# Expert results added into a table in memory by the scatter itself, and the table copied to the output

## The chip, the core and the metric

One core of one Trainium2 chip runs the whole program in a single launch. The metric is device time in microseconds. The core has five engines with instruction streams of their own (TensorE for products, VectorE and ScalarE for element work, GpSimd, which also issues indirect DMAs, and SyncE, which issues plain DMAs), and they meet through semaphores. The profile calls them PE, DVE, ACT, POOL and SP.

## The reference

Two blocks work on 1024 tokens (2 sequences of 512) of width 256. Block 0 is a gated linear attention with its MLP, beside a ternary feed-forward. Block 1 is an attention with rotary angles, beside a second attention that is followed by a mixture of 8 experts, 2 for each token. Only the end of block 1 matters here:

```
xn = _layernorm(x, axis=-1)
x = x + _L1_attn_ref(xn, ...) + _L1_ffn_ref(xn, ...)
# inside _L1_ffn_ref, after its attention:
residual = x
xn = _rmsnorm(x, w_ln2)
# top 2 of 8 experts, softmax weights cw[t, e]
y = einsum('ehi,eti->eth', Wd, silu(hg) * hu)      # each expert's output for each token
return residual + einsum('eth,te->th', y, cw)
```

So each output row is one residual row (everything but the experts) plus two weighted expert rows.

## The kernel before

The kernel sorts (token, choice) pairs by expert into blocks of 128 rows. There are 16 blocks' worth of pairs and up to 7 more for the remainders, so `BLOCKS` is 23; unused rows of a block carry a spare row number. A sorted row (`ROW` = 258 values) holds the token's 256 normed values, its weight (column 256) and the row to which the result goes (column 257). GpSimd puts the rows into `sorted_rows` in memory with 16 indirect DMAs ("put", eight for each choice, L2204). SyncE loads them back in three parts, `rows` (blocks 0 to 7), `xga` (8 to 18) and `xgc` (19 to 22), at L729, and streams the experts' weights into `wall`, eight loads of 1.5 MB (L722).

The blocks then run one after the other. For a block TensorE turns its rows (L1051), multiplies gate and up weights (L782, split into high and low parts), turns the hidden values (L776) and multiplies the down weights (L782). VectorE multiplies the result by the row's weight into one of four buffers `ys` (L2040), after a wait that the buffer's former scatter has landed. GpSimd scatters the 128 rows of 1 KB to `results` in memory (L2212), each pair to a row of its own: first choices to rows 0 to 1023, second choices to 1024 to 2047, unused ones beyond. Nothing is added there, so scatters don't wait for one another.

When all 23 scatters have landed (SyncE's wait at L745), SyncE loads the two halves of `results` into `yt` by eight DMAs of 256 KB (L749). VectorE adds them to the residual rows `X`, two adds for each of four parts (L2049, L2050), and SyncE stores each part to `out` (L754). `X` itself is complete once VectorE has added the last product of the attention's output (L1789).

The order of the work is a list written out by hand (`ORDER`): each engine walks it and issues what is its own, in order. SyncE's DMAs are issued in program order on one queue, GpSimd's on another.

Of the kernel before, what the change touches and what calls it, by code (L numbers as in the profile page):

```python
# [22 lines left out]
F32 = mybir.dt.float32  # L23
# [83 lines left out]
def build(nc, orders, w_pack, t_pack, c_pack, r_pack, e_pack, vec_pack, bias_pack, x_in, out):  # L107
    from contextlib import ExitStack
    ctx = ExitStack()
    with ctx:  # L110
# [131 lines left out]
                     for n in ns] + [("xgc", [BLOCKS - XGA - NT, ROW], F32)], xt_at)  # L242
        assert o <= mlp_at
        moe.update(m)
        m, _ = plan([("yt", [2, NT, D], F32)], region + 4608)
        moe.update(m)
        m, _ = plan([("ys", [NYS, D], F32)], xa_at)
        moe.update(m)
        m, _ = plan([("A3h", [KC, CH], F32R), ("A3l", [KC, CH], F32R)], region + 4608)
# [40 lines left out]

        banks = [ctx.enter_context(nc.psum_tensor(f"bank{i}", [P, CH], F32)) for i in range(8)]
        pieces = nc.dram_tensor("pieces", [4, 4, 3, P, CH], BF16).ap()
        results = nc.dram_tensor("results", [(2 * NT + BLOCKS) * P, D], F32).ap()
        sorted_rows = nc.dram_tensor("sorted_rows", [BLOCKS * P, ROW], F32).ap()


# [11 lines left out]
        s_put = [sem("first_choice_rows_put"), sem("second_choice_rows_put")]  # L308
        s_wb = [sem(f"expert_weights{i}_loaded") for i in range(NE)]
        s_xg = [sem(f"sorted_rows{i}_loaded") for i in range(len(XG_PARTS))]  # L310
        s_res = [sem(f"block_result{i}_put") for i in range(NYS)]
        s_yt = [sem(f"results{i}_loaded") for i in range(NT // 2)]
        dve_chain = tally("dve_chain")
        act_chain = tally("act_chain")
        pool_chain = tally("pool_chain")
# [55 lines left out]
        bhid = tally("block_hidden")  # L371
        bht = tally("block_hidden_turned")
        by = tally("block_result")
        summed = tally("output_summed")


        units = [("ff", c) for c in range(NC)] + [("sw", c) for c in range(NC)]
# [206 lines left out]
                ORDER.append(("bw", i + 1, 1))  # L584
            ORDER += [("dn", i - 1), ("ht", i)]
        ORDER.append(("dn", BLOCKS - 1))
        ORDER += [("sum", h) for h in range(NT // 2)]

        def spare(c, i):

# [46 lines left out]
        def _(sp):  # L637
# [102 lines left out]
            sp.wait_ge(*w_split.upto(len(JOBS) - 1))  # L740
            sp.wait_ge(*mm.upto(("wout", 3, 1)))
            sorted_part(1)
            sorted_part(2)
            for i in range(NYS):
                sp.wait_ge(s_res[i], 16 * ((BLOCKS - 1 - i) // NYS + 1))  # L745
            for h in range(NT // 2):
                for j in range(2):
                    r0 = (j * NT + 2 * h) * P
                    sp.dma_start(moe["yt"][:, j, 2 * h:2 * h + 2, :], results[r0:r0 + 2 * P, :].rearrange("(t p) d -> p t d", p=P))\  # L749
                        .then_inc(s_yt[h], 16)  # L750
            for h in range(NT // 2):
                sp.wait_ge(*summed.upto(h))
                c, t0 = h // 2, h % 2 * 2 * P
                sp.dma_start(out[c, t0:t0 + 2 * P, :].rearrange("(t p) d -> p t d", p=P), X[:, 2 * h:2 * h + 2, :])\  # L754
                    .then_inc(s_out, 16)
            sp.wait_ge(s_out, 16 * (NT // 2))


        @block.tensor
# [702 lines left out]
        def _(dve):  # L1462
# [417 lines left out]
            for it in ORDER:  # L1880
# [82 lines left out]
                elif op == "qk":  # L1963
                    if tile(it[1])[0] == 0:
                        qk_rows(it[1])
                    if it[1] % 2 == 1:
                        v_rows(it[1])
                elif op == "feat":
                    part_rest(it[1])
                elif op == "s":  # L1970
                    maxima(it[1])
                elif op == "mxp":
                    max_parts(it[1])
                elif op == "ott":
                    att_rows(it[1])
                elif op == "at":
                    _, n, k = it
                    xh, xl, cs, _t0 = turned(n)
                    low(xl[:, k, cs], side(n == 3, k), xh[:, k, cs], ("at", n, k))
                elif op == "wout":  # L1980
                    out_rows(it[1], it[2])
                elif op == "xm":
                    c = it[1]
                    if it[2] == 0:
                        for pr in range(2):
                            dve.wait_ge(*dproj.upto(("wout", c, pr)))
                        stats(XA, c)
                    elif it[2] in (1, 2):
                        rms_factors(it[2])
                    else:  # L1990
                        ln2_rows(c)
                elif op == "mt":
                    _, c, k = it
                    cs = slice(c * CH, (c + 1) * CH)
                    low(XTl[:, k, cs], 7, XTh[:, k, cs], ("mt", 1, c, k))
                elif op == "lgt":
                    router_top(it[1])
                elif op == "rt":
                    (router_index, router_weights)[it[2]](it[1])
                elif op == "place":  # L2000
                    place_rows()
                elif op == "owner":
                    place_owners()
                elif op == "gu":

                    i = it[1]
                    dve.wait_ge(*mm.upto(("gu", i, 1)))
                    dve.wait_ge(*bgate.upto(i))
                    if i >= 2:
                        dve.wait_ge(*mm.upto(("ht", i - 2)))  # L2010
                    nc.vector.tensor_tensor(moe["bhm"][:, i % 2, :], moe["bsg"][:, i % 2, :], banks[2 + i % 2][:], ALU.mult)\
                        .then_inc(*bhid.tick(i))
                elif op == "bx":

                    i = it[1]
                    dve.wait_ge(*bxh.upto(i))
                    if i >= 2:
                        dve.wait_ge(*mm.upto(("gu", i - 2, 1)))
                    nc.vector.tensor_tensor(moe["xl"][:, i % 2], banks[rows_bank(i)][:, 0:D].rearrange("p (k n) -> p k n", k=KC),
                                            moe["xh"][:, i % 2].bitcast(F32), ALU.subtract).then_inc(*bxl.tick(i))  # L2020
                elif op == "bw":

                    _, i, half = it
                    if half == 0:
                        if i == 0:
                            dve.wait_ge(*placed.upto("owner"))
                        place = dve.value_load(L1["place_i"][0:1, i:i + 1], min_val=0, max_val=(NE - 1) * EW)
                        dve.wait_ge(s_wb[min(i, NE - 1)], 16)
                    dve.wait_ge(*wsh.upto((i, half)))
                    if i == 1 and half == 1:  # L2030
                        dve.wait_ge(*mm.upto(("wout", 3, 1)))
                    nc.vector.tensor_tensor(weight_part("l", i, half), wall[:, bass.ds(place + half * KC * EI, KC * EI)],  # L2032
                                            weight_part("h", i, half).bitcast(F32), ALU.subtract).then_inc(*wsl.tick((i, half)))
                elif op == "dn":

                    i = it[1]
                    dve.wait_ge(*mm.upto(("dn", i)))
                    if i >= NYS:
                        dve.wait_ge(s_res[i % NYS], 16 * (i // NYS))
                    nc.vector.tensor_scalar(moe["ys"][:, i % NYS, :], banks[5 + 2 * (i % 2)][:, 0:D],  # L2040
                                            block_rows_of(i)[:, D:D + 1], None, ALU.mult).then_inc(*by.tick(i))
                elif op == "sum":

                    h = it[1]
                    x = X[:, 2 * h:2 * h + 2, :]
                    for pr in range(2):
                        dve.wait_ge(*dproj.upto(("wout", 2 + h // 2, pr)))
                    dve.wait_ge(s_yt[h], 32)
                    link(nc.vector.tensor_tensor(x, x, moe["yt"][:, 0, 2 * h:2 * h + 2, :], ALU.add))  # L2049
                    nc.vector.tensor_tensor(x, x, moe["yt"][:, 1, 2 * h:2 * h + 2, :], ALU.add).then_inc(*summed.tick(h))  # L2050


        @block.gpsimd
        def _(pool):
# [74 lines left out]
            for it in ORDER:  # L2129
# [32 lines left out]
                elif op == "ones":  # L2162

                    pool.wait_ge(*y.upto(SWS[-1]))
                    for a in range(2):
# [3 lines left out]
                    nc.gpsimd.memset(L1["blank"][:], 0.0).then_inc(*blank_set.tick("zero"))  # L2169
                    nc.gpsimd.memset(L1["spare"][:], 0.0).then_inc(*blank_set.tick("shares"))  # L2170
                    pool.wait_ge(*blank_set.upto("shares"))
                    nc.gpsimd.iota(L1["spare"][:, :, 1].bitcast(I32), [[P, BLOCKS]], base=2 * NT * P, channel_multiplier=1)\
                        .then_inc(*blank_set.tick("rows"))
                    nc.gpsimd.iota(rows[:, :, D + 1].bitcast(I32), [[P, NT]], base=0, channel_multiplier=1)\
                        .then_inc(*blank_set.tick("tokens"))
# [13 lines left out]
                elif op == "put":  # L2189
# [5 lines left out]
                    if j == 1:  # L2195
# [1 line left out]
                        nc.gpsimd.tensor_scalar(rows[:, :, D], L1["share"][:, 1, :], 1.0, 0.0, ALU.mult, ALU.add)\  # L2197
                            .then_inc(*blank_set.tick("share"))
                        pool.wait_ge(*blank_set.upto("share"))
                        nc.gpsimd.iota(rows[:, :, D + 1].bitcast(I32), [[P, NT]], base=NT * P, channel_multiplier=1)\  # L2200
                            .then_inc(*blank_set.tick("second"))
                        pool.wait_ge(*blank_set.upto("second"))
                    for g in range(NT):
                        nc.gpsimd.indirect_dma_start(  # L2204
                            sorted_rows, bass.IndirectOffsetOnAxis(ap=L1["slot_i"][:, j, g:g + 1], axis=0), rows[:, g, :], None,
# [1 line left out]
                elif op == "dn":  # L2207

                    i = it[1]
                    pool.wait_ge(*by.upto(i))  # L2210
                    pool.wait_ge(s_xg[rows_part(i)], 16)
                    nc.gpsimd.indirect_dma_start(  # L2212
                        results, bass.IndirectOffsetOnAxis(ap=block_rows_of(i)[:, D + 1:D + 2].bitcast(U32), axis=0),
                        moe["ys"][:, i % NYS, :], None, bounds_check=(2 * NT + BLOCKS) * P - 1, oob_is_err=True).then_inc(s_res[i % NYS], 16)


def pack_inputs(inp):
# [91 lines left out]
```

## Time and profile before

| | us |
|---|---|
| median of 3 runs (lowest to highest) | 747.32 (744.15 to 748.09) |
| the profiled execution | 744.26 |
| its span, from first to last instruction | 741.0 |
| PE busy / DVE busy / ACT busy / POOL busy | 572.8 / 520.0 / 313.5 / 228.3 |

The times of the profile are microseconds from the start of the span. A chain of waits is the list of what each step waited for, followed back from the last instruction. Granted clock is the TensorE clock as a share of its full speed. DMA share is the mean busy share of the core's 16 DMA engines.

### The profile page before, as it was taken

Reading aid. Unit: us, or ns where it says so; the run is one execution under the profiler, and the core shown is the slowest. Engines: PE = TensorE matmul, PEld = TensorE weight load, DVE = VectorE, ACT = ScalarE, POOL = GpSimd, SP = SyncE. Lnnn points to the kernel's source line nnn. Section 1 sums busy time; section 2 is a strip of 40 time slices with the busy share of each in tenths; the row PEclk is TensorE's granted clock in tenths of the full one; section 3 lists DMA queues with packets and bytes.
Section 4 is the critical chain, followed back from the end, with each engine's and each line's share of the span. In section 5 each row is a group of like instructions: output and inputs, shape, how many; then the busy total and the mean of one; then the engine's idle time right before and its main releaser. Section 6 shows DMA issues by size and latency. Waiting matters only on the chain.

```text
span 741.0 us, 10969 instructions
## 1 busy us (share of the span) xinstructions
PE 572.8 (77%) x3666; PEld 408.9 (55%) x3666; DVE 520.0 (70%) x1121; ACT 313.5 (42%) x569; POOL 228.3 (31%) x238
## 2 busy tenths in 40 slices
PE   3842458968654869999778998898887679999990
PEld 2731336745432658889434555555544268888880
DVE  5968998659676865686874867777774157777763
ACT  1467542212101212345334654454543556666640
POOL 3137455634265643447520001001014201211210
PEclk9875569988885989999778999999998899999996
DMA  5112200000011300188995434220006568000005
GB/s 177 41 30 63 77 12 0 1 0 1 0 40 42 87 0 1 37 148 172 268 223 92 81 63 77 47 54 2 2 20 227 183 235 321 30 23 30 26 25 184
DMA packets 32588, 58.21 MB, mean 79 GB/s; under 512 B 6806, under 2 KB 24502, under 8 KB 29974
## 3 DMA queue, kind: packets, MB, share of 16 engines
q1 hardware_dynamic: 30278, 52.19, 26.8%
q0 software_dynamic: 1872, 5.13, 2.0%
q8 instruction: 30, 0.49, 0.3%
q10 hardware_dynamic: 384, 0.20, 0.1%
q14 instruction: 24, 0.20, 0.1%
HBM read 41.70 MB, written 15.51 MB: 77 GB/s over the span
## 4 chain that ended last, share of the span: by engine, by line
PE 36%; DVE 8%; DMA 4%; ACT 3%; POOL 2%; issue 2%; SPq 1%; another core or an unknown queue 1%; ACTq 0%; POOLq 0%; DVEq 0%
PE bank L782 18%; PE bank L1034 4%; PE bank L1011 4%; PE bank L776 4%; DVE small L1749 3%; PE bank L984 3%; DMA Qs<-mT 2%; PE bank L1013 1%; PE bank L986 1%; DMA pieces<-P 1%; ACT PTa L1323 1%; SPq L677 1%; PE bank L1051 1%; POOL P3c L2181 1%
## 5 line engine op out<-in xcount | busy, mean ns | idle before, releaser
L1749 DVE TENSOR_REDUCE small<-bank 128x1 f32<-128x256 f32 (+3 forms) x256 | 107.6, 483 | 16.0 <-PE bank L986 15.1
L984 PE MATMUL bank<-Ks,Qs 96*128 96x256 bf16 (+3 forms) x256 | 66.3, 326 | 8.8 <-DVE small L1749 5.7
L1011 PE MATMUL bank<-Qs,Ks 99*128 99x512 bf16 (+3 forms) x256 | 61.9, 318 | 13.9 <-DMA Qs<-mT 7.0
L2032 DVE TENSOR_TENSOR wl<-wall,wh 128x1024 fp32r<-128x1024 f32 x46 | 56.2, 1222 | 22.2 <-ACT wh L1443 20.9
L1323 ACT ACTIVATE PTb<-bank 128x512 f32<-128x512 f32 (+1 forms) x96 | 44.1, 530 | 43.1 <-PE bank L1013 28.2
L1323 ACT ACTIVATE PTa<-bank 128x512 f32<-128x512 f32 (+1 forms) x96 | 43.7, 530 | 40.4 <-PE bank L1013 23.5
L1011 PEld LDWEIGHTS bank<-Qs,Ks 99*128 99x128 bf16 x256 | 26.0, 102 | 58.8 <-issue 26.9
L986 PE MATMUL bank<-maskb,identb 128*128 128x128 bf16 x256 | 55.1, 234 | 0.0
L1013 PE MATMUL bank<-identb,maskb 128*128 128x128 bf16 x256 | 49.2, 229 | 0.0
L1443 ACT CAST wh<-wall 128x1024 fp32r x46 | 48.0, 1044 | 1.5 <-issue 0.3
L782 PE MATMUL bank<-wall,hT 128*128 x184 | 43.5, 379 | 0.8 <-ACT hT L1458 0.8
L2188 POOL TENSOR_TENSOR X<-X,XA 128x1024 f32<-128x1024 f32 x2 | 4.7, 2363 | 121.4 <-DVE XA L1789 121.4
L984 PEld LDWEIGHTS bank<-Ks,Qs 96*128 96x128 bf16 x256 | 25.8, 102 | 28.3 <-DVE small L1749 19.7
L1620 DVE TENSOR_TENSOR_SCAN S<-AT,bank 128x512 f32<-128x512 f32 x32 | 39.0, 1220 | 2.2 <-POOL QS L2112 0.7
L924 PE MATMUL bank<-VT,sel 128*128 128x512 f32 x32 | 19.0, 610 | 25.7 <-DVE S L1620 25.4
L782 PEld LDWEIGHTS bank<-wall,hT 128*128 128x128 f32 x184 | 34.7, 189 | 6.3 <-issue 1.0
L782 PE MATMUL bank<-wh,xh 128*128 128x512 f32 x92 | 38.2, 415 | 0.0
L782 PE MATMUL bank<-XTh,wgu 128*128 128x512 f32 x64 | 31.0, 484 | 8.8 <-DVE hm L1592 8.8
L2112 POOL TENSOR_TENSOR QSX<-QT,S 128x512 f32<-128x512 f32 x24 | 31.5, 1314 | 16.2 <-DVE S L1620 16.1
L782 PE MATMUL bank<-wl,xh 128*128 128x512 f32 x92 | 36.2, 393 | 0.0
L782 PE MATMUL bank<-wh,xl 128*128 128x512 f32 x92 | 35.8, 389 | 0.0
L1287 ACT ACTIVATE sq<-hm 128x512 f32<-128x512 f32 x16 | 10.1, 631 | 58.0 <-DVE hm L1592 54.9
(361 smaller groups left out, 1578.7 us busy)
## 6 DMA issues: line engine op xcount, KB each, us to landing
wall<-e_pack SPq DMA_DIRECT2D x8, 1536.0 KB, 8.0
Qs<-pieces SPq DMA_DIRECT2D x48, 128.0 KB, 6.1
stg<-w_pack SPq DMA_DIRECT2D x18, 256.0 KB, 2.7
pieces<-P SPq DMA_DIRECT2D x9, 512.0 KB, 9.6
wf<-t_pack SPq DMA_DIRECT2D x12, 256.0 KB, 2.7
Ks<-pieces SPq DMA_DIRECT2D x8, 384.0 KB, 5.2
sorted_rows<-blank SPq DMA_DIRECT2D x1, 2944.0 KB, 14.9
Ks<-pieces SPq DMA_DIRECT2D x8, 256.0 KB, 5.3
```

The source lines that it names most:

```text
L776: last = nc.tensor.transpose(banks[b][:, t * P:(t + 1) * P], rows(t), ident[:])
L782: last = nc.tensor.matmul(outap, a, b_, start=start and i == 0, stop=stop and i == n - 1, **kw)
L984: nc.tensor.matmul(banks[b][:, o:o + w], Q[0:96, h, i * P:(i + 1) * P], K[0:96, h, 0:w], start=True, stop=False)
L986: last = nc.tensor.matmul(banks[b][:, o + w - P:o + w], identb[:], maskb[:], start=False, stop=True)
L1011: nc.tensor.matmul(banks[b][:, o:o + w], K[0:99, h, j * P:(j + 1) * P], Q[0:99, h, j * P:CH], start=True, stop=False)
L1013: last = nc.tensor.matmul(banks[b][:, o:o + P], maskb[:], identb[:], start=False, stop=True)
L1323: nc.scalar.activation(pt[:, g % 4, lo_:lo_ + w], banks[b][:, 0:w], ACT.Exp).then_inc(*ex.tick((g, i_)))
L1443: nc.scalar.copy(weight_part("h", i, half), wall[:, bass.ds(place + half * KC * EI, KC * EI)])\
L1620: nc.vector.tensor_tensor_scan(L0["S"][:, i % 2, :], L0["AT"][:, c * CH:(c + 1) * CH], banks[i % 2][:], 0.0, ALU.mult, ALU.add).then_inc(* ...
L1749: last = nc.vector.tensor_reduce(mxv[:, i, h:h + 1], banks[b][:, o:o + w], AX.X, ALU.max, negate=True)
L2032: nc.vector.tensor_tensor(weight_part("l", i, half), wall[:, bass.ds(place + half * KC * EI, KC * EI)], weight_part("h", i, half).bitcast( ...
L2112: nc.gpsimd.tensor_tensor(readout(i), L0["QT"][:, c * CH:(c + 1) * CH], L0["S"][:, i % 2, :], ALU.mult).then_inc(*qs.tick(i))
```

## The change

The scatter of a block adds into the table (`compute_op=ALU.add`) in place of writing. The table has one row for each token (both choices name the same row) and spare rows behind, and it is filled with the residual rows `X` beforehand by two DMAs of 512 KB that SyncE issues between the loads of `xga` and `xgc`. The first scatter waits for these two (`s_base`), each further scatter for the one before it (`s_res`, one semaphore where there were four). VectorE's wait for a free `ys` buffer goes by the same semaphore. The loads of `yt`, the eight adds and the four stores go; after the last scatter SyncE copies the table to `out` by two DMAs from memory to memory. In the second put GpSimd no longer writes new row numbers.

```diff
-        results = nc.dram_tensor("results", [(2 * NT + BLOCKS) * P, D], F32).ap()
+        results = nc.dram_tensor("results", [(NT + BLOCKS) * P, D], F32).ap()
...
             sorted_part(1)
+            for c in range(NC):
+                sp.wait_ge(*dproj.upto(("wout", 2 + c, 1)))
+                sp.dma_start(results[c * CH:(c + 1) * CH, :].rearrange("(t p) d -> p t d", p=P), X[:, c * TPC:(c + 1) * TPC, :])\
+                    .then_inc(s_base, 16)
             sorted_part(2)
-            for i in range(NYS):
-                sp.wait_ge(s_res[i], 16 * ((BLOCKS - 1 - i) // NYS + 1))
-            for h in range(NT // 2):
-                for j in range(2):
-                    r0 = (j * NT + 2 * h) * P
-                    sp.dma_start(moe["yt"][:, j, 2 * h:2 * h + 2, :], results[r0:r0 + 2 * P, :].rearrange("(t p) d -> p t d", p=P))\
-                        .then_inc(s_yt[h], 16)
-            for h in range(NT // 2):
-                sp.wait_ge(*summed.upto(h))
-                c, t0 = h // 2, h % 2 * 2 * P
-                sp.dma_start(out[c, t0:t0 + 2 * P, :].rearrange("(t p) d -> p t d", p=P), X[:, 2 * h:2 * h + 2, :])\
+            sp.wait_ge(s_res, 16 * BLOCKS)
+            for c in range(NC):
+                sp.dma_start(out[c].rearrange("(p t) d -> p t d", p=P), results[c * CH:(c + 1) * CH, :].rearrange("(p t) d -> p t d", p=P))\
                     .then_inc(s_out, 16)
...
                     if i >= NYS:
-                        dve.wait_ge(s_res[i % NYS], 16 * (i // NYS))
+                        dve.wait_ge(s_res, 16 * (i - NYS + 1))
...
-                    dve.wait_ge(s_yt[h], 32)
-                    link(nc.vector.tensor_tensor(x, x, moe["yt"][:, 0, 2 * h:2 * h + 2, :], ALU.add))
-                    nc.vector.tensor_tensor(x, x, moe["yt"][:, 1, 2 * h:2 * h + 2, :], ALU.add).then_inc(*summed.tick(h))
...
-                        nc.gpsimd.iota(rows[:, :, D + 1].bitcast(I32), [[P, NT]], base=NT * P, channel_multiplier=1)\
-                            .then_inc(*blank_set.tick("second"))
-                        pool.wait_ge(*blank_set.upto("second"))
...
                     pool.wait_ge(s_xg[rows_part(i)], 16)
+                    if i == 0:
+                        pool.wait_ge(s_base, 16 * NC)
+                    else:
+                        pool.wait_ge(s_res, 16 * i)
                     nc.gpsimd.indirect_dma_start(
                         results, bass.IndirectOffsetOnAxis(ap=block_rows_of(i)[:, D + 1:D + 2].bitcast(U32), axis=0),
-                        moe["ys"][:, i % NYS, :], None, bounds_check=(2 * NT + BLOCKS) * P - 1, oob_is_err=True).then_inc(s_res[i % NYS], 16)
+                        moe["ys"][:, i % NYS, :], None, bounds_check=(NT + BLOCKS) * P - 1, oob_is_err=True,
+                        compute_op=ALU.add).then_inc(s_res, 16)
```

## Rows read from the trace of the kernel before

**Rows 1.** Busy time by stretch: PE, PEld, DVE, ACT, POOL (count), clock, DMA share, GB/s.
```profile
366.00:372.00 6.00, 5.83 (x30) 2.50 (x28) 5.83 (x18) 0.57 (x1) 0.00 (x0) 0.50 1.08 377
...
640.00:716.00 76.00, 76.00 (x384) 64.61 (x383) 55.80 (x74) 49.40 (x74) 14.62 (x15) 1.00 0.08 27
728.00:729.00 1.00, 0.00 (x0) 0.00 (x0) 0.00 (x0) 0.00 (x0) 0.00 (x0) 0.50 0.00 0
...
733.00:737.00 4.00, 0.00 (x0) 0.00 (x0) 2.76 (x5) 0.00 (x0) 0.00 (x0) 0.50 1.01 348
```

**Rows 2.** Chain of waits, the last stretch: start, us, what.
```profile
716.45 4.48 PE bank L782 x20
...
724.16 0.49 DVE ys L2040
...
724.68 0.03 POOLq L2212
724.71 0.49 issue
725.20 0.22 POOLq L110
725.42 2.41 DMA results<-ys,xgc
...
727.98 0.36 SPq L749
...
729.41 4.55 DMA yt<-results
...
737.69 0.69 DVE X L2050
```

**Rows 3.** SyncE's own waits: for what, us in total, times, longest.
```profile
SPq L745 <- DMA results<-ys,xgc: 108.6, 1, 108.6
```

**Rows 4.** The loads and adds of yt: duration ns min/median/max, first and last start.
```profile
L749 SPq DMA_DIRECT2D yt<-results x8: 360/469/471, 728.0 to 731.5; - x8
L2049 DVE TENSOR_TENSOR X<-X,yt x4: 692/692/693, 731.6 to 737.0; 128x512 f32<-128x512 f32 x4
...
DMA to landing us min/median/max: 2.8/4.5/5.4
```

**Rows 5.** Line 754, the stores to the output.
```profile
L754 SPq DMA_DIRECT2D out<-X x4: 372/376/378, 733.0 to 738.4; - x4
...
DMA to landing us min/median/max: 2.1/2.4/4.5
```

**Rows 6.** Timeline of GpSimd, the scatters of blocks 0, 4, 20, 21 and 22.
```profile
615.10 0.97 POOL L2212 DMA_INDIRECT results<-ys,rows  x1 [35.11 <-DVE ys L2040]
...
635.29 0.97 POOL L2212 DMA_INDIRECT results<-ys,rows  x1 [3.88 <-DVE ys L2040]
...
717.64 0.97 POOL L2212 DMA_INDIRECT results<-ys,xgc  x1 [4.17 <-DVE ys L2040]
722.24 0.97 POOL L2212 DMA_INDIRECT results<-ys,xgc  x1 [3.62 <-DVE ys L2040]
725.42 0.97 POOL L2212 DMA_INDIRECT results<-ys,xgc  x1 [2.22 <-DVE ys L2040]
```

**Rows 7.** Line 2212, the scatters: from issue to landing.
```profile
DMA to landing us min/median/max: 2.4/2.4/3.1
```

**Rows 8.** Timeline of GpSimd, around the second put of sorted rows.
```profile
568.78 0.21 POOL L2197 TENSOR_SCALAR rows<-share 128x8 f32<-128x8 f32 x1 [7.39 <-DMA sorted_rows<-rows,slot_i]
569.07 0.14 POOL L2200 IOTA rows<- 128x8 int32 x1
570.00 1.03 POOL L2204 DMA_INDIRECT sorted_rows<-rows,slot_i  x1 [0.79 <-POOL rows L2200]
571.33 0.98 POOL L2204 DMA_INDIRECT sorted_rows<-rows,slot_i  x1 [0.30 <-issue]
```

**Rows 9.** Timeline of SyncE's DMAs, 606 to 620.
```profile
609.80 0.38 SPq L729 DMA_DIRECT2D xga<-sorted_rows  x1
610.23 8.99 SPq L729 DMA_DIRECT2D xgc<-sorted_rows  x1
```

**Rows 10.** Busy time by stretch of 2 us (columns as in rows 1).
```profile
612.00:614.00 2.00, 2.00 (x14) 1.72 (x13) 2.00 (x4) 0.45 (x1) 0.00 (x0) 1.00 1.00 422
...
622.00:624.00 2.00, 2.00 (x14) 1.80 (x13) 2.00 (x4) 0.25 (x2) 0.00 (x0) 1.00 1.10 364
...
626.00:628.00 2.00, 2.00 (x11) 1.72 (x10) 1.99 (x3) 1.24 (x2) 0.00 (x0) 1.00 0.30 101
628.00:630.00 2.00, 2.00 (x14) 1.73 (x13) 1.48 (x3) 0.95 (x3) 0.00 (x0) 1.00 0.00 0
```

**Rows 11.** Timeline of DVE: the last residual rows, and block 4's result.
```profile
607.38 1.28 DVE L1789 TENSOR_TENSOR X<-bank,X 128x512 f32<-128x512 f32 x2
...
634.04 0.48 DVE L2040 TENSOR_SCALAR ys<-bank,rows 128x256 f32<-128x256 f32 x1
```

More of the change, by code:

```diff
@@ L244, in build @@
         moe.update(m)
-        m, _ = plan([("yt", [2, NT, D], F32)], region + 4608)
-        moe.update(m)
         m, _ = plan([("ys", [NYS, D], F32)], xa_at)
@@ L310, in build @@
         s_xg = [sem(f"sorted_rows{i}_loaded") for i in range(len(XG_PARTS))]
-        s_res = [sem(f"block_result{i}_put") for i in range(NYS)]
-        s_yt = [sem(f"results{i}_loaded") for i in range(NT // 2)]
+        s_base = sem("residual_rows_written")
+        s_res = sem("block_results_added")
         dve_chain = tally("dve_chain")
@@ L373, in build @@
         by = tally("block_result")
-        summed = tally("output_summed")
         units = [("ff", c) for c in range(NC)] + [("sw", c) for c in range(NC)]
@@ L586, in build @@
         ORDER.append(("dn", BLOCKS - 1))
-        ORDER += [("sum", h) for h in range(NT // 2)]
         def spare(c, i):
@@ L742, in _ @@
             sorted_part(1)
+            for c in range(NC):
+                sp.wait_ge(*dproj.upto(("wout", 2 + c, 1)))
+                sp.dma_start(results[c * CH:(c + 1) * CH, :].rearrange("(t p) d -> p t d", p=P), X[:, c * TPC:(c + 1) * TPC, :])\
+                    .then_inc(s_base, 16)
             sorted_part(2)
-            for i in range(NYS):
-                sp.wait_ge(s_res[i], 16 * ((BLOCKS - 1 - i) // NYS + 1))
-            for h in range(NT // 2):
-                for j in range(2):
-                    r0 = (j * NT + 2 * h) * P
-                    sp.dma_start(moe["yt"][:, j, 2 * h:2 * h + 2, :], results[r0:r0 + 2 * P, :].rearrange("(t p) d -> p t d", p=P))\
-                        .then_inc(s_yt[h], 16)
-            for h in range(NT // 2):
-                sp.wait_ge(*summed.upto(h))
-                c, t0 = h // 2, h % 2 * 2 * P
-                sp.dma_start(out[c, t0:t0 + 2 * P, :].rearrange("(t p) d -> p t d", p=P), X[:, 2 * h:2 * h + 2, :])\
+            sp.wait_ge(s_res, 16 * BLOCKS)
+            for c in range(NC):
+                sp.dma_start(out[c].rearrange("(p t) d -> p t d", p=P), results[c * CH:(c + 1) * CH, :].rearrange("(p t) d -> p t d", p=P))\
                     .then_inc(s_out, 16)
-            sp.wait_ge(s_out, 16 * (NT // 2))
+            sp.wait_ge(s_out, 16 * NC)
         @block.tensor
@@ L2038, in _ @@
                     if i >= NYS:
-                        dve.wait_ge(s_res[i % NYS], 16 * (i // NYS))
+                        dve.wait_ge(s_res, 16 * (i - NYS + 1))
                     nc.vector.tensor_scalar(moe["ys"][:, i % NYS, :], banks[5 + 2 * (i % 2)][:, 0:D],
                                             block_rows_of(i)[:, D:D + 1], None, ALU.mult).then_inc(*by.tick(i))
[L2042 to L2047, printed above, removed]
-                    dve.wait_ge(s_yt[h], 32)
-                    link(nc.vector.tensor_tensor(x, x, moe["yt"][:, 0, 2 * h:2 * h + 2, :], ALU.add))
-                    nc.vector.tensor_tensor(x, x, moe["yt"][:, 1, 2 * h:2 * h + 2, :], ALU.add).then_inc(*summed.tick(h))
         @block.gpsimd
@@ L2171, in _ @@
                     pool.wait_ge(*blank_set.upto("shares"))
-                    nc.gpsimd.iota(L1["spare"][:, :, 1].bitcast(I32), [[P, BLOCKS]], base=2 * NT * P, channel_multiplier=1)\
+                    nc.gpsimd.iota(L1["spare"][:, :, 1].bitcast(I32), [[P, BLOCKS]], base=NT * P, channel_multiplier=1)\
                         .then_inc(*blank_set.tick("rows"))
```

## The prediction, made before the change was run

> **What bounds the kernel now.** I read first the busy time by stretch. From 640 to 716 us TensorE is busy 76.00 of 76.00 us at the full granted clock, VectorE 55.80, GpSimd 14.62, and the DMA engines stand at a share of 0.08 [rows 1]. So the 23 expert blocks go at TensorE's pace, and GpSimd's scatters start one every 5.15 us: block 4 at 635.29, block 20 at 717.64, 16 steps in 82.35 us [rows 6]. The last two come closer, 4.60 and 3.18 us behind their forerunners, because no next block's products stand between.
>
> Then the chain of waits [rows 2]. After the last product VectorE scales the block (724.16 to 724.65), GpSimd needs 0.77 us to get its scatter going (725.42), and the scatter lands 2.41 us later, at 727.83. From there nothing but the way out is left: loads of `yt` issued from 727.98, adds, stores, end of the span at 741.0. That is 741.0 - 727.83 = 13.17 us in which TensorE is idle; SyncE had waited 108.6 us for that landing [rows 3]. The change aims at these 13.17 us and pays in the scatters.
>
> **The way out, part by part.** Removed: eight loads of 256 KB, issued at 0.47 us each, 4.5 us to landing in the median; eight adds of 0.69 us, most of them beside the loads; four stores, the last issued at 738.4, 2.4 us to landing [rows 4, 5]. In place of them stand two copies of 512 KB from memory to memory, which no row shows. I build them from a store: 2.4 us for 256 KB, of which 0.262 MB / 348 GB/s = 0.75 us is data (the rate of loads and stores together, 733 to 737 us [rows 1]), so 1.65 us is fixed. Both copies together move 1.05 MB: 3.0 us at 348 GB/s. The second one's issue, 0.4 us, lies under the first one's data. With 0.15 us from landing to SyncE's first issue (727.83 to 727.98 [rows 2]) and 0.2 us from last landing to the end (738.4 + 2.4 = 740.8 against 741.0), the new way out is 0.15 + 1.65 + 3.0 + 0.2 = 5.0 us. Its ends: 4.8 us at the 377 GB/s that plain writes to memory reach from 366 to 372 us [rows 1], 8.0 us if a packet that is read from memory and written to memory halves the rate (6.0 us of data). I take 5.0: a load and a store also read each packet once and write it once, and both rates stand near 350. Saved: 13.17 - 5.0 = 8.2 us.
>
> **The scatter that adds.** Call T its time from GpSimd's start to landing. A plain one takes T = 2.41 us [rows 2, 7]; nothing in the trace adds in a DMA. From below: 2.41, if the read of the old rows hides wholly. From above: the read lands before the write sets off, 2.41 plus the shortest load of `results`, 2.8 us [rows 4], so 5.2 us. I take 3.3, nearer the lower end. The old rows are 131 KB more to read, 0.4 us at 348 GB/s, and I allow 0.5 us once for the later start of the writes; the packets of one scatter are independent, so that start should be paid once and not for each row. A gain below 2.41 is excluded: the same bytes are still written.
>
> By the Trainium skill (Collectives: The Full Stack, section "The bandwidth ceiling: the fold count and why AG ≠ RS ≠ AR") an add in the DMA engine costs no cycles of its own but a second read on the same ring, which halves the rate. With that T would be about 2.8, and the sum 1.0 us better; no row here shows an add. Against the change speaks the table in DMA: Bandwidth & Descriptors, section "Latency and other measured facts": an access to memory takes 0.2 us on average but 2 us at high load. At high load T would come near 4.8 and the chain below would not hold; by the DMA share of 0.08 the load is low where most of the scatters run.
>
> **The waits between scatters.** Before, four semaphores let scatters overlap. Now a scatter waits for the landing of the one before. Behind that wait on GpSimd's queue stand only the later scatters. The gap from the wait's end to the next start lies between 0.30 us (scatters back to back in the second put [rows 8]) and 0.77 us (from `ys` done to the scatter [rows 2]); I take 0.75, as for a semaphore that has to be waited for. So the period of the chain is T + 0.75 = 4.05 us, below the 5.15 us of TensorE: in the steady stretch the wait costs nothing. At the end it does: block 21's scatter starts at 722.24 and lands at 725.54, block 22's starts at 726.29 in place of 725.42 and lands at 729.59 in place of 727.83. Cost: 1.76 us.
>
> **The base rows and the start of the chain.** `X` is complete at 608.66 [rows 11], and SyncE reaches the two new DMAs at 610.2, after `xga` is issued [rows 9]. Issuing `xgc` there held SyncE 8.99 us, because the queue was full of weight loads; now the first base write is held so. Nobody waits for SyncE before the end. The data run dry at about 626.6 (0.30 of the window from 626 to 628 [rows 10]); the base writes go ahead of the 0.53 MB of `xgc` (1.4 us at 364 GB/s), and their 1.05 MB take 2.8 us at 377 GB/s. So their data end at 626.6 - 1.4 + 2.8 = 628.0, they land half a microsecond later, and scatter 0 starts at 628.5 + 0.75 = 629.2, not at 615.10. `xgc`, 2.8 us later, is wanted only for block 19, near 695 us: free.
>
> This is the delicate point: the chain begins 14 us late and must catch up. Scatter i can start at 629.2 + 4.05 i by the chain and at 614.7 + 5.15 i by TensorE; the lines cross at block 13. VectorE's wait for a free buffer bites first at block 4: scatter 0 lands at 632.5, `ys` wants its buffer at 634.04 [rows 11], so 1.5 us are to spare and 1.1 us more with each block. Behind that wait on VectorE stand the low parts of the next block's rows and weights, so a late landing there would stop TensorE.
>
> **Small edits.** The second put loses an iota of 0.14 us and its wait; its rows feed a load issued at 581.95 that block 0 needs at 598: nothing.
>
> **Sum.** 8.2 - 1.76 = 6.4 us. The profiled execution: span 741.0 - 6.4 = 734.6, time 744.26 - 6.4 = 737.9. That execution lay at the low end of the runs (744.15, 747.32, 748.09); from the median it would be 740.9, from the mean of all four (746.0) 739.6. I give 740.0.
>
> **Rivals.** First, the slower side: the accumulate is too slow for the chain. The time from 629.2 to the last start, 725.42, is 96.2 us for 22 periods, 4.37 each. Beyond that the end is set by 629.2 + 22 (T + gap) + T + 5.0. It equals 741.0 at T = 3.93 with the gap of 0.75 and at T = 4.36 with 0.30; every 0.1 us of T more costs 2.3 us. At T = 4.5 and a gap of 0.5 the span is 748.7 and the time 752.0, at T = 5.2 and 0.75 it is 770 and 773.6. For it: the deciding value is only 0.6 us above mine, and T is the one number that no row shows. Against it: a plain scatter leaves 1.5 us to that point, and 23 scatters run on idle DMA engines.
>
> Second, the copy from memory to memory runs at half rate: way out 8.0 us, end at 729.59 + 8.0 = 737.6, time 740.9 from 744.26, a gain of 3.4. For it: both sides are in memory. Against: the rates above.
>
> Third, the base lands late, because the second write is held on SyncE as the first is: landing near 632 rather than 628.5. Scatter 0 then lands near 636, VectorE's block 4 waits 2 us and TensorE with it; gain 4.4 us, or less with a T over 3.3, since the chain has 92.7 us left. For it: the 8.99 us [rows 9]. Against: by 620 the queue has room, since the weights are through.
>
> **How the numbers follow.** A measurement of this kernel can tell some 0.5%, 3.7 us, from no change. Forecast 0.60, with its own range 736 to 743. First rival 0.25, of which 0.02 falls within 3.7 us. Second 0.09, within. Third 0.06, half within, half faster. So faster 0.63, same 0.14, slower 0.23. Low end 735.5: T = 2.41 hides all and the way out is 4.8 us, a gain of 8.4 us. High end 757: the first rival to about T = 4.5 with the full gap (757.5); beyond it I leave 0.12.
>
> **What would show it.** In the changed profile: scatters from about 629 on at even distances of 4 us up to about block 13, then every 5.15 us; T read from issue to landing, 3.3 us; the last landing at 729 to 730, two copies, and the end about 5 us later; TensorE still full from 640 to 716; no wait of VectorE at L2040. Wrong would be: scatters spaced over 4.4 us to the end, VectorE waiting for them, or a way out of 8 us.

## The result, and the profile after

The change made the kernel slower: median 752.98 us (748.39 to 758.01, 12 runs) against 745.51 us before (12 runs), ratio 1.0104 with a 95% interval of 1.0071 to 1.0137. Forecast was 740.0. The measured time lies inside the stated range, but on the other side of no change: it is the case that stood as first rival. The profiled execution took 752.64 us with a span of 750.7, 9.7 us over the span before.

The chain of waits of the changed kernel, from 700 us on (start, us, what; dots stand for steps left out, most of them short steps of GpSimd's queue):

```profile
711.47 4.13 DMA results<-ys,xga
...
715.74 0.70 issue
716.44 4.48 DMA results<-ys,xga
...
721.05 0.70 issue
721.76 5.04 DMA results<-ys,xga
...
726.89 0.49 DVE ys L2032
...
736.77 3.77 DMA results<-ys,xgc
```

The chain before ran through TensorE until 724 [rows 2]. Now it runs from scatter to scatter, and TensorE is not on it. TensorE itself lost nothing in the steady stretch (columns as in rows 1):

```profile
640.00:716.00 76.00, 76.00 (x384) 64.62 (x383) 55.47 (x76) 50.12 (x75) 29.16 (x15) 1.00 0.24 27
```

GpSimd's busy time there went from 14.62 to 29.16 us and the DMA share from 0.08 to 0.24, for the same bytes. The timeline of GpSimd, scatters of blocks 0, 1, 14 and 19 to 22 (the brackets give the idle time before and what ended it):

```profile
629.69 1.93 POOL L2195 DMA_INDIRECT results<-ys,rows  x1 [49.34 <-DMA results<-X]
634.73 1.61 POOL L2195 DMA_INDIRECT results<-ys,rows  x1 [3.12 <-DMA results<-ys,rows]
...
701.13 2.07 POOL L2195 DMA_INDIRECT results<-ys,xga  x1 [3.08 <-DMA results<-ys,xga]
...
727.64 1.54 POOL L2195 DMA_INDIRECT results<-ys,xgc  x1 [4.34 <-DVE ys L2032]
732.19 1.54 POOL L2195 DMA_INDIRECT results<-ys,xgc  x1 [3.01 <-DMA results<-ys,xgc]
736.77 1.54 POOL L2195 DMA_INDIRECT results<-ys,xgc  x1 [3.04 <-DMA results<-ys,xgc]
741.38 1.54 POOL L2195 DMA_INDIRECT results<-ys,xgc  x1 [3.07 <-DMA results<-ys,xgc]
```

Behind the first, every scatter is released by the landing of the one before. The row at 727.64 names VectorE, but the add before it had landed at 721.76 + 5.04 = 726.80, and 0.84 us lie between, as behind the other landings; the result that VectorE finished then was block 22's, not block 19's. Before, every scatter in rows 6 was released by VectorE's result. The distance is (741.38 - 629.69) / 22 = 5.08 us, as long as TensorE's 5.15 us for a block, so the chain that starts 14 us late makes up nothing. Line 2195, GpSimd's part of a scatter and its landing:

```profile
L2195 POOL DMA_INDIRECT results<-ys,xga x11: 1542/2017/2197, 670.3 to 721.8; - x11
...
L2195 POOL DMA_INDIRECT results<-ys,xgc x4: 1542/1542/1543, 727.6 to 741.4; - x4
...
DMA to landing us min/median/max: 3.7/4.2/5.0
```

A plain scatter took GpSimd 0.97 us and landed after 2.4 [rows 6, 7]. The way out, issues of the copies, and busy time by stretch while they run:

```profile
745.05 1.26 SPq L746 DMA_DIRECT2D out<-results  x2
```

```profile
746.00:747.00 1.00, 0.00 (x0) 0.00 (x0) 0.00 (x0) 0.00 (x0) 0.00 (x0) 0.50 1.31 459
747.00:748.00 1.00, 0.00 (x0) 0.00 (x0) 0.00 (x0) 0.00 (x0) 0.00 (x0) 0.50 0.17 66
748.00:749.00 1.00, 0.00 (x0) 0.00 (x0) 0.00 (x0) 0.00 (x0) 0.00 (x0) 0.50 1.25 524
```

From the first issue to the end are 750.7 - 745.05 = 5.65 us. So the 9.7 us are made up of two terms: the way out shrank by 13.17 - 5.65 = 7.5 us, and the last landing moved from 727.83 to about 745.0, 17.2 us later.

### The profile page after: what moved, and what is told of

Read it like the earlier page. It is cut to its first block, busy times and chain, and to the rows that moved or that the text cites. A ratio compares the mean times of both kernels' runs of the same rounds, so it can differ in the third digit from the quotient of the medians.

```text
span 750.7 us, 10946 instructions
## 1 busy us (share of the span) xinstructions
PE 570.8 (76%) x3666; PEld 407.7 (54%) x3666; DVE 515.4 (69%) x1113; ACT 313.6 (42%) x569; POOL 249.0 (33%) x237
## 3 DMA queue, kind: packets, MB, share of 16 engines
q0 software_dynamic: 4080, 5.13, 4.4%
## 4 chain that ended last, share of the span: by engine, by line
PE 20%; DMA 15%; DVE 9%; issue 4%; ACT 2%; POOL 2%; SPq 2%; another core or an unknown queue 1%; POOLq 0%; ACTq 0%; DVEq 0%
DMA results<-ys,xga 6%; DMA results<-ys,rows 5%; DVE small L1741 4%; PE bank L1026 4%; PE bank L774 4%; PE bank L1003 4%; PE bank L976 4%; PE bank L768 2%; DMA results<-ys,xgc 1%; DMA Qs<-mT 1%; PE bank L978 1%; PE bank L1005 1%; DMA results<-X 1%; SPq L741 1%; ACT PTa L1315 1%
## 5 line engine op out<-in xcount | busy, mean ns | idle before, releaser
L2170 POOL TENSOR_TENSOR X<-X,XA 128x1024 f32<-128x1024 f32 x2 | 4.7, 2364 | 120.3 <-DVE XA L1781 120.3
L2195 POOL DMA_INDIRECT results<-ys,rows x8 | 16.1, 2008 | 70.8 <-DMA results<-X 49.3
```

## The experiments

Executions differ by some microseconds ahead of the expert blocks, where the kernels differ little (an iota, and from e3 on the first half of the base rows in all but e5 and e10). So beside the ratio to the kernel before the table gives, from each profile, the time from VectorE's start on the first block's result to the end of the span. The ratio stands on all runs, the other columns on one execution: that of e3 was the fastest of its runs, those of e7 and e10 the slowest.

| kernel | ratio to before (95%) | span | first result | from there to the end |
|---|---|---|---|---|
| before | 1 | 741.0 | 613.84 | 127.2 |
| changed | 1.0104 (1.0071 to 1.0137) | 750.7 | 614.35 | 136.4 |
| e1, plain scatters in the chain | 0.9918 (0.9888 to 0.9948) | 736.3 | 616.05 | 120.3 |
| e2, adds without the chain | 0.9925 (0.9895 to 0.9955) | 738.6 | 616.96 | 121.6 |
| e3, base rows early | 1.0042 (1.0014 to 1.0069) | 741.1 | 611.60 | 129.5 |
| e4, e3 with two queues for the copy | 1.0015 (0.9987 to 1.0044) | 741.0 | 612.13 | 128.9 |
| e5, VectorE light | 1.0008 (0.9981 to 1.0035) | 745.0 | 616.09 | 128.9 |
| e6, e3 with loads held back | 1.0018 (0.9988 to 1.0048) | 742.9 | 612.78 | 130.1 |
| e7, e6 into the output | 0.9893 (0.9854 to 0.9931) | 739.0 | 615.51 | 123.5 |
| e8, e7 with smaller loads | 0.9862 (0.9828 to 0.9896) | 731.1 | 613.41 | 117.7 |
| e9, e3 into the output | 0.9904 (0.9868 to 0.9941) | 733.7 | 614.48 | 119.2 |
| e10, changed, into the output | 0.9943 (0.9914 to 0.9973) | 743.3 | 616.72 | 126.6 |

**The theory and its rival.** Theory: an add takes so long to land that the chain of waits, started late, can't catch up. Rival: the waits, or the base rows written among the loads, cost by themselves.

### e1: plain scatters in the same chain

```diff
-                        moe["ys"][:, i % NYS, :], None, bounds_check=(NT + BLOCKS) * P - 1, oob_is_err=True,
-                        compute_op=ALU.add).then_inc(s_res, 16)
+                        moe["ys"][:, i % NYS, :], None, bounds_check=(NT + BLOCKS) * P - 1, oob_is_err=True).then_inc(s_res, 16)
```

> The scatters write again in place of adding (so a token's row holds one expert's result alone), with the base rows and the chain of waits kept. If the loss comes from how long an add takes to land (4.25 us in the median against 2.41 for a plain scatter), the period of the chain falls to 2.4 + 0.8 = 3.2 us, the chain that starts near 629.7 catches up with TensorE (5.15 us a block) by about block 8, the last scatter lands near 728 and the span is about 728 + 5.7 = 734. If the loss comes from the waits themselves or from the base rows written among the loads, the scatters stay 5 us apart or the last landing stays near 745 and the span near 750.

The span was 736.3. GpSimd's timeline, blocks 0, 1, 10, 11 and 12:

```profile
631.62 1.21 POOL L2195 DMA_INDIRECT results<-ys,rows  x1 [51.15 <-DMA results<-X]
635.16 0.97 POOL L2195 DMA_INDIRECT results<-ys,rows  x1 [2.33 <-DMA results<-ys,rows]
...
669.16 0.97 POOL L2195 DMA_INDIRECT results<-ys,xga  x1 [2.33 <-DMA results<-ys,xga]
673.92 0.97 POOL L2195 DMA_INDIRECT results<-ys,xga  x1 [3.79 <-DVE ys L2032]
679.07 0.97 POOL L2195 DMA_INDIRECT results<-ys,xga  x1 [4.17 <-DVE ys L2032]
```

The chain starts just as late, but its steps, mostly 3.3 to 3.9 us, catch up by block 11, a little later than forecast, and from there VectorE's results release the scatters again. From the first result to the end e1 needs 6.9 us less than the kernel before, close to the 6.4 that the prediction hoped to gain: waits and base rows as such cost nothing that shows, and the rival falls. With a T of 2.4 us the change would have gained 0.8%.

### e2: adds without the chain

```diff
-                    else:
-                        pool.wait_ge(s_res, 16 * i)
...
+                        nc.gpsimd.iota(rows[:, :, D + 1].bitcast(I32), [[P, NT]], base=NT * P, channel_multiplier=1)
```

> The scatters add, but second choices go to rows of their own that are not copied out (their share of the result is left out), so no two scatters touch one row and none waits for another; four semaphores as in the kernel before. If the chain is what makes the add dear, every scatter starts when its result is ready, the last one near 725.5, lands 3.7 us later near 729.2, and the span is about 729.2 + 5.7 = 735. If an add costs by itself (GpSimd's 2 us for one, or the four result buffers coming free late so that VectorE and TensorE wait), the blocks go over 5.15 us apart and the span is over 741.

The span was 738.6, 121.6 us behind the first result; it is over the expected 735 mainly because the blocks of this execution began 2.6 us later than those of the changed kernel (616.96 against 614.35). Line 2197 and two scatters of its timeline:

```profile
L2197 POOL DMA_INDIRECT results<-ys,xga x11: 1542/1542/1542, 659.4 to 710.9; - x11
```

```profile
705.74 1.54 POOL L2197 DMA_INDIRECT results<-ys,xga  x1 [3.60 <-DVE ys L2033]
710.89 1.54 POOL L2197 DMA_INDIRECT results<-ys,xga  x1 [3.62 <-DVE ys L2033]
```

An add that waits for nobody is free beside TensorE: the scatters go at 5.15 us. So neither the add (e2) nor the chain (e1) is dear alone; both together are. And GpSimd's part is 1.54 us in all scatters that start right behind VectorE's result, where in the chain most took about 2.0.

### e3 and e4: base rows early, and the copy on two queues

```diff
             sorted_part(0)
+            sp.wait_ge(*dproj.upto(("wout", 2, 1)))
+            sp.dma_start(results[0 * CH:1 * CH, :].rearrange("(t p) d -> p t d", p=P), X[:, 0 * TPC:1 * TPC, :])\
+                .then_inc(s_base, 16)
...
+            sp.wait_ge(*dproj.upto(("wout", 3, 1)))
+            sp.dma_start(results[1 * CH:2 * CH, :].rearrange("(t p) d -> p t d", p=P), X[:, 1 * TPC:2 * TPC, :])\
+                .then_inc(s_base, 16)
+            for k in range(NE - EARLY, NE):
                 expert_weights(k)
...
+            act.wait_ge(s_res, 16 * BLOCKS)
+            act.dma_start(out[1].rearrange("(p t) d -> p t d", p=P), results[CH:2 * CH, :].rearrange("(p t) d -> p t d", p=P))\
+                .then_inc(s_out, 16)
```

The last three lines are e4's alone.

> The changed kernel with the base rows written earlier: the first half right behind the load of the first sorted rows, the second half ahead of the last three expert weights. If the late start of the chain is what the loss is made of, scatter 0 starts near 615 as before the change; with a period of 4.25 + 0.83 = 5.1 us the chain just keeps up with TensorE's 5.15, the last scatter starts near 727 and lands near 731, and the span is about 736.5, some 0.5% under the kernel before. If the length of the period alone decides, or loads beside the first adds stretch them over 5.15 us, the chain falls behind from the start and the span is 741 or more.

> As the kernel with the early base rows, and the second half of the copy to the output issued from ScalarE's queue at the same time as the first from SyncE's. If the second issue (0.6 us behind the first) sets the way out, it shrinks from 5.65 to about 5.0 us and the span is 0.6 us under that kernel's; if the rate from memory to memory sets it, nothing changes.

GpSimd's timeline of e3, blocks 0, 1, 2 and 22:

```profile
612.86 1.58 POOL L2199 DMA_INDIRECT results<-ys,rows  x1 [34.68 <-DVE ys L2036]
624.15 2.33 POOL L2199 DMA_INDIRECT results<-ys,rows  x1 [9.71 <-DMA results<-ys,rows]
630.12 1.81 POOL L2199 DMA_INDIRECT results<-ys,rows  x1 [3.64 <-DMA results<-ys,rows]
...
730.91 1.54 POOL L2199 DMA_INDIRECT results<-ys,xgc  x1 [2.98 <-DMA results<-ys,xgc]
```

By the two profiles the late start is 6.9 us of the loss (136.4 to 129.5); by the ratios it is (1.0104 - 1.0042) x 745 = 4.6 us. Either way it is the larger part, but not all. The chain now begins on time and loses its lead at once: the first add, issued beside the weight loads, lands after 10.4 us. Behind it the chain goes in steps of (730.91 - 624.15) / 21 = 5.08 us and, again, catches up with nothing. e3 stayed slower than the kernel before, and both readings of the expectation were half right.

In e4 both halves of the copy were issued at 735.2 and the end came 5.8 us later. With one queue it comes 5.65 us (changed kernel) to 6.5 us (e3: issue at 734.6, end at 741.1) after the first issue. So against e3 alone the way out is some 0.7 us shorter, as expected of two queues, but the kernels with one queue differ among themselves by as much; a gain is not shown. The data of the two copies came in two bursts, as in the changed kernel (busy time by stretch of e4):

```profile
736.00:737.00 1.00, 0.00 (x0) 0.00 (x0) 0.00 (x0) 0.00 (x0) 0.00 (x0) 0.50 1.36 393
737.00:738.00 1.00, 0.00 (x0) 0.00 (x0) 0.00 (x0) 0.00 (x0) 0.00 (x0) 0.50 0.34 131
738.00:739.00 1.00, 0.00 (x0) 0.00 (x0) 0.00 (x0) 0.00 (x0) 0.00 (x0) 0.50 1.14 492
```

### e5: why GpSimd takes 2 us

```diff
-                    nc.vector.tensor_tensor(weight_part("l", i, half), wall[:, bass.ds(place + half * KC * EI, KC * EI)],
-                                            weight_part("h", i, half).bitcast(F32), ALU.subtract).then_inc(*wsl.tick((i, half)))
+                    n = KC * EI if i < 2 else 8
+                    nc.vector.tensor_tensor(weight_part("l", i, half)[:, 0:n], wall[:, bass.ds(place + half * KC * EI, n)],
+                                            weight_part("h", i, half).bitcast(F32)[:, 0:n], ALU.subtract).then_inc(*wsl.tick((i, half)))
```

> The changed kernel with VectorE's two subtractions for a block's low weight parts cut from 1024 columns to 8 from block 2 on (so the low parts are stale; TensorE does the same products). If GpSimd's longer time for a scatter (2.0 us in most, 1.54 us in the last four, where VectorE is idle) comes from VectorE reading both operands beside it, nearly all scatters take 1.54 us, an add lands in 3.7 us, the period falls to 4.5 us, the last scatter starts near 729.5 and the span is about 739. If the 2 us have another cause, the scatters stay 5 us apart and the span near 750.

Line 2196:

```profile
L2196 POOL DMA_INDIRECT results<-ys,xga x11: 1542/1542/1542, 671.1 to 717.1; - x11
L2196 POOL DMA_INDIRECT results<-ys,rows x8: 1542/1555/1583, 632.6 to 666.4; - x8
...
DMA to landing us min/median/max: 3.6/3.8/5.2
```

With VectorE's subtractions cut to 8 columns every scatter takes 1.54 to 1.58 us, whatever its phase, and an add lands in 3.8 us in the median. The scatters started between 632.60 and 735.37, so the step is 4.67 us against 5.08. The expectation of 739 missed by 6 us: this execution's chain began 2.9 us later (632.6), and the step was 4.67, not 4.53. The cause it was to test is shown: VectorE's subtraction, which reads two operands from the on-chip memory, makes GpSimd's part of an adding scatter 0.5 us longer. That fits the Trainium skill (SBUF — State Buffer, section "Who interferes with whom"): a VectorE instruction with two such inputs contends with a GpSimd instruction that reads there. The scatter takes its row numbers (`block_rows_of`) from that memory; whether this is the read that is held up, no run here shows.

### e6 to e10: towards a better version

```diff
             # e6: late loads wait for adds to land
+            sp.wait_ge(s_res, 16)
+            expert_weights(NE - 1)
...
+            sp.wait_ge(s_res, 48)
             sorted_part(1)
...
+            sp.wait_ge(s_res, 80)
             sorted_part(2)
             # e7, e9, e10: the output is the table
-        results = nc.dram_tensor("results", [(NT + BLOCKS) * P, D], F32).ap()
+        results = out.rearrange("c t d -> (c t) d")
...
-            for c in range(NC):
-                sp.dma_start(out[c].rearrange("(p t) d -> p t d", p=P), results[c * CH:(c + 1) * CH, :].rearrange("(p t) d -> p t d", p=P))\
-                    .then_inc(s_out, 16)
...
-                        moe["ys"][:, i % NYS, :], None, bounds_check=(NT + BLOCKS) * P - 1, oob_is_err=True,
+                        moe["ys"][:, i % NYS, :], None, bounds_check=NT * P - 1, oob_is_err=False,
                         compute_op=ALU.add).then_inc(s_res, 16)
             # e8: as e7, the last expert weights in two halves, xga in two parts, one load behind each landing
```

> The kernel with the early base rows, and the late loads held back: the last expert weights until the first add has landed, the rows of blocks 8 to 18 until the third, those of blocks 19 to 22 until the fifth. If the 10.5 us of the first add in the kernel with the early base come from the loads queued before it, it now lands in 4 to 6 us, the chain stays within 2 us of TensorE, the last scatter starts near 727 to 728 and the span is about 737. If the first add is slow for itself, scatter 1 still starts near 624 and the span stays at 741.

> As the kernel with paced loads, with the output itself as the table: base rows and adds go into it, spare rows lie out of bounds and are dropped, and there is no copy. The way out falls from 5.7 us to 0.3 us after the last landing: with a last landing near 731 the span is about 731.5, 1.2% under the kernel before. If dropping rows makes GpSimd slower, the scatters take over 1.54 us even where VectorE is idle and the gain is smaller.

> As the kernel that adds into the output, with the held-back loads cut into pieces of 0.5 to 0.8 MB, one behind the landing of each of the first five adds (two halves of the last expert weights, then the rows of blocks 8 to 12, 13 to 18 and 19 to 22). If it was the 1.5 MB loads that stretched the adds beside them to 8 us (and held the rows of block 8 back until TensorE waited), each add now lands in 4 to 5.5 us, TensorE does not wait near 638, the chain stays on time and the last landing comes 117 to 119 us after VectorE's first block result, against 123 in the kernel that adds into the output. If any load beside an add costs it as much, it stays at 122 or more.

> Base rows early, adds into the output, loads not held back. The first add lands after some 10 us as in the kernel with the early base rows, the others follow 5 us apart, the last landing comes 123 us after VectorE's first block result (734.6 - 611.6 there) and the end 0.3 us later: about the same as with the loads held back, some 0.8% under the kernel before.

> The changed kernel with the base rows where the change puts them, and the output itself as the table, without a copy. If the copy is worth its 5.7 us and the late chain the rest, the last landing stays 130.7 us after VectorE's first block result (745.0 - 614.35) and the end comes 0.3 us later: 5.4 us under the changed kernel, still 3 to 4 us over the kernel before.

e6 failed by my pacing. The first add landed sooner (6.4 us), but the second one met the 1.5 MB of weights and landed after 7.4, so the third landed late, and the rows of block 8 were asked for only at 633.36. Waits of e6 from 630 to 650 (engine, line, waited for: us in total, times, longest):

```profile
PEld bank L1051 <- DMA xga<-sorted_rows: 3.9, 1, 3.9
```

TensorE lost 3.9 us there. But the end was set by the chain, which lost the gain by itself: the add of block 3, beside the load of `xga`, again took 7.4 us, and the first four steps took 642.33 - 614.04 = 28.3 us where e3 needed 640.42 - 612.86 = 27.6. e7 has the same stall, but no copy, and is 1.1% under the kernel before. e8 cuts the held-back loads into pieces; GpSimd's timeline, blocks 0, 1, 2, 21 and 22:

```profile
614.74 1.58 POOL L2203 DMA_INDIRECT out<-ys,rows  x1 [36.21 <-DVE ys L2040]
622.61 2.25 POOL L2203 DMA_INDIRECT out<-ys,rows  x1 [6.29 <-DMA out<-ys,rows]
628.03 1.95 POOL L2203 DMA_INDIRECT out<-ys,rows  x1 [3.17 <-DMA out<-ys,rows]
...
722.49 1.54 POOL L2203 DMA_INDIRECT out<-ys,xgc  x1 [2.01 <-DMA out<-ys,xgc]
726.04 1.54 POOL L2203 DMA_INDIRECT out<-ys,xgc  x1 [2.00 <-DMA out<-ys,xgc]
```

The first add still took 7.0 us. TensorE no longer waits, the last scatter lands after 2.7 us at 728.7, which is 115.3 us behind the first result, and the kernel is at 0.9862, median 732.93 us: better than both kernels of this case. e9, without any pacing, is at 0.9904; the intervals of the two overlap, so whether the 1.5 us between their profiles belong to the pacing is open.

e9 and e10 came out better than expected (116.9 us to the last landing where I had 123; 0.9943 where I had a loss). Some adds into the output are a microsecond shorter than any add into the table: the wait for the one before is 2.0 to 2.5 us in place of 3.0, as in the two rows above. Here spare rows are dropped, and the bytes moved show what was in these blocks. Busy time by stretch while block 21 is added, first in e8, then in the changed kernel:

```profile
722.40:726.00 3.60, 1.30 (x7) 0.79 (x5) 0.48 (x1) 0.00 (x0) 1.54 (x1) 1.00 0.02 0
```

```profile
736.60:741.20 4.60, 0.00 (x0) 0.00 (x0) 0.00 (x0) 0.00 (x0) 1.54 (x1) 0.50 0.28 29
```

29 GB/s over 4.6 us is the block's 0.13 MB; in e8 nothing is moved, so all 128 rows of this block are spare, and the same holds for blocks 20 and 22, whose stretches also show 0 GB/s. On this input the last three adds of the chain bring no token anything. In the changed kernel they take the time from the landing of block 19 (727.64 + 3.71 = 731.35) to about 745.0, 13.7 us, more than the whole loss of 9.7. No run left empty blocks out, so what that would be worth is not shown.

The end came worse than expected: 2.4 us behind the last landing, not 0.3. GpSimd's closing step in e8 (line 110; duration ns, start):

```profile
L110 POOLq DRAIN  x1: 5028/5028/5028, 725.8 to 725.8; - x1
```

It begins beside the last scatter and ends at 725.8 + 5.0 = 730.8. In the kernels with more work behind the last landing it ends before that work does (in the changed kernel it starts at 741.2, lasts 5.5 us, and the span ends at 750.7).

## Why the prediction was wrong

**The step that failed** is "The scatter that adds". T was put at 3.3 us; it measured 3.7 to 5.0, 4.2 in the median. I sized only what the DMA engines add (0.4 us for the second read, 0.5 for the later writes) and left GpSimd's part at its 0.97 us without a word. It is 1.54 us with VectorE out of the way and about 2.0 beside it (e2, e5): 0.57 and 0.5 us that stood in no term. Behind GpSimd's part a plain scatter needs 2.41 - 0.97 = 1.44 us, an add 3.7 - 1.54 = 2.2: 0.7 us more, close to the 0.9 that I had allowed. The packets show that an add is cut finer. Queue of GpSimd's DMAs: packets, MB, share, in the kernel before and in the changed one:

```profile
q0 software_dynamic: 1872, 5.13, 2.0%
```

```profile
q0 software_dynamic: 4080, 5.13, 4.4%
```

The (4080 - 1872) / 23 = 96 packets more for a scatter make 144 where there were 1872 / 39 = 48 (16 puts and 23 scatters), for the same megabytes. By the rule that the prediction cites from the Trainium skill (Collectives: The Full Stack), two reads at half the rate, T would have been an estimated 2.8 us; the trace does not agree here, the undisturbed add takes 3.7.

**The first rival was the right reading of the mechanism.** Its formula, with the measured values, gives 629.69 + 22 x 5.08 + 3.7 + 5.65 = 750.8 us, and the span is 750.7; as the 5.08 is itself read from the first and the last start, this shows that no term is missing, no more. The deciding period of 4.37 us fits: e1, with steps of mostly 3.3 to 3.9, caught up; the changed kernel, at 5.08, and e5, at 4.67, did not. The rival's formula breaks even at 3.93 + 0.75 = 4.68 us, and e5 came out even with the kernel before (1.0008), in part by luck, as its way out was 5.8 and not 5.0 us. My chance of 0.25 was too low for a rival whose deciding value lay 0.3 us above my period, on the one number that no row showed. When such a term is multiplied by 22, its spread belongs in the chances.

**The other steps.** The base rows and the start of the chain held: landing forecast at 628.5, scatter 0 at 629.2, measured 628.83 and 629.69. In the chain of waits of the changed kernel, around the base rows:

```profile
610.74 8.65 SPq L741
...
619.45 9.38 DMA results<-X
```

The first write held SyncE 8.65 us, the second only some 2 us, so the third rival did not come. The gap was 0.84 (740.54 to 741.38) rather than 0.75 us, which is 2 us over 22 steps. The way out was 5.65 us rather than 5.0, inside the bounds. The data took no longer than forecast: all of it lies in the three windows from 746 to 749 above, (459 + 66 + 524) / 3 = 350 GB/s with the near silence between the two copies, so the second rival's half rate did not come. What is over lies ahead of 746 and behind 749; no row says what it was. VectorE's wait for a free buffer (L2040, L2032 in the changed kernel), forecast as none, came once, 4.7 us for block 22's; the chain was behind by then, so it cost nothing.

## What to carry to other kernels

A wait from each DMA to the next turns its latency into a throughput: compare the whole period (issuing engine, landing, restart) with the pace of what feeds it, and ask whether a late start can ever be made up. An indirect DMA that adds costs the issuing engine as well as the DMA engines (GpSimd 1.54 us against 0.97 here), more so beside VectorE. If results are added in memory at all, let the table be the output itself (1.0104 to 0.9943 here) and write its base early (1.0104 to 1.0042). Keeping large loads away from the first adds shortened these; its worth for the whole is not shown. And look for steps of a chain that carry nothing, as the three empty blocks here.

## What the runs showed that I had not expected

- GpSimd's part of an indirect scatter of 128 rows: 0.97 us plain (up to 1.58 in some early blocks of e1), 1.54 us with an add, up to 2.6 us with an add beside VectorE (e2, e5, and the scatter at 710.82 in e9).
- An add issued beside 1.5 MB loads landed after 10.4 us (e3), undisturbed after 3.7.
- Two copies of 512 KB from memory to memory moved their data in two bursts, from one queue or from two (changed kernel, e4).
- An add whose 128 rows are all dropped still takes 2.7 us to land, against 3.7 (blocks 20 to 22 of e8).
- GpSimd's closing step ended 2.1 us after the last indirect DMA had landed (e8: 730.8 against 728.7).
